# Token normalisation by rows sent round instead of transposes, and new orders in chunk 0, in an RWKV layer on eight cores

**Profile.** The page is one execution under the profiler, slowest core; times in us unless marked ns, Lnnn a source line. Parts: engine busy times, 40 slices in busy tenths (PEclk is TensorE's granted clock), DMA queues, the critical chain, the costliest instruction groups (busy, mean ns, idle before and its releaser), DMA issues.

```text
span 3016.3 us, 43283 instructions; the slowest of 8 cores (3003.1 to 3016.3 us)
## 1 busy us (share of the span) xinstructions
PE 2855.7 (95%) x14086; PEld 1274.1 (42%) x14086; DVE 1962.5 (65%) x2814; ACT 1454.2 (48%) x1903; POOL 50.4 (2%) x80
## 2 busy tenths in 40 slices
PE   3555999999999999999999999999999999999999
PEld 1222444444444444444444444444444444444444
DVE  6787577483857748485674848567483856748382
ACT  1566173552726356272634627264462726446271
POOL 1001110000000000000000000000000000000000
PEclk9777999999999999999999999999999999999999
DMA  9674783433525243352524335152433515344341
GB/s 249 181 224 149 159 210 95 146 114 102 157 74 161 84 144 116 101 161 68 161 86 144 116 99 168 61 163 92 132 124 98 171 53 164 96 124 117 97 120 46
DMA packets 191036, 386.51 MB, mean 128 GB/s; under 512 B 21089, under 2 KB 21218, under 8 KB 190818
## 3 DMA queue, kind: packets, MB, share of 16 engines
q1 hardware_dynamic: 176450, 346.25, 37.5%
q0 software_dynamic: 10064, 20.72, 4.1%
q10 hardware_dynamic: 4304, 16.78, 1.7%
HBM read 350.89 MB, written 48.23 MB: 132 GB/s over the span
## 4 chain that ended last, share of the span: by engine, by line
PE 88%; DMA 4%; DVE 3%; SPq 2%; issue 2%; ACT 1%; POOL 0%; DVEq 0%; ACTq 0%; POOLq 0%
PE PA L367 28%; PE PA L348 27%; PE PV L431 7%; PE PK L306 7%; PE PA L306 7%; PE PV L306 7%; DMA xg<-w_wpj 2%; SPq L1103 2%; DMA stg<-w_wfc 1%; PE PA L354 1%; PE PA L413 1%; PE PA L376 1%; PE PA L316 1%; PE PK L298 1%; DVE pm L653 1%
## 5 line engine op out<-in xcount | busy, mean ns | idle before, releaser
L348 PE MATMUL PA<-xn_ct,ring 128*128 128x512 bf16 x4096 | 924.0, 383 | 59.5 <-DVE ring L706 56.1
L367 PE MATMUL PA<-wpj,h 128*128 128x512 bf16 x4000 | 883.9, 379 | 0.5 <-ACT h L900 0.5
L348 PEld LDWEIGHTS PA<-xn_ct,ring 128*128 128x128 bf16 x4096 | 401.1, 98 | 562.4 <-issue 83.7
L367 PEld LDWEIGHTS PA<-wpj,h 128*128 128x128 bf16 x4000 | 390.0, 98 | 476.0 <-issue 8.8
L865 ACT ACTIVATE xg<-PA,scl 128x512 f32<-128x512 f32 x128 | 86.3, 686 | 761.5 <-PE PA L376 752.5
L635 DVE TENSOR_TENSOR xg<-xg,PV 128x512 f32<-128x512 f32 x128 | 87.9, 687 | 440.4 <-PE PV L431 353.3
L580 DVE TENSOR_TENSOR_SCAN ext<-vw,ext,PK 128x512 f32<-128x512 f32 x128 | 164.0, 1281 | 303.7 <-PE PK L306 285.0
L900 ACT ACTIVATE h<-PA,vec,scl 128x512 bf16<-128x512 f32 x512 | 356.6, 776 | 1.6
L900 ACT ACT_TABLE_LOAD x128 | 164.2, 1283 | 237.1 <-PE PA L354 236.1
L306 PE MATMUL PA<-xr,ring 128*128 128x512 bf16 x1024 | 225.2, 381 | 24.2 <-DVE xr L552 24.2
L306 PE MATMUL PK<-xk,ring 128*128 128x512 bf16 x1024 | 243.2, 380 | 0.0
(11 more groups left out here) (111 smaller groups left out, 2397.5 us busy)
## 6 DMA issues: line engine op xcount, KB each, us to landing
ring<-wfc_s SPq DMA_DIRECT2D x480, 256.0 KB, 2.9
xg<-xd SPq DMA_DIRECT2D x128, 256.0 KB, 2.8
y<-xg SPq DMA_DIRECT2D x128, 256.0 KB, 2.0
xld<-xd SPq DMA_DIRECT2D x62, 512.0 KB, 4.3
ring<-wr_s SPq DMA_DIRECT2D x112, 256.0 KB, 4.9
ring<-wk_s SPq DMA_DIRECT2D x112, 256.0 KB, 2.9
ring<-wv_s SPq DMA_DIRECT2D x112, 256.0 KB, 2.9
stg<-w_wfc SPq DMA_DIRECT2D x8, 2048.0 KB, 41.8
```

What stands on the lines that cost most here:

```text
L348: t = e.matmul(p, w[:, cb * 128:(cb + 1) * 128], xn_ct[:, o:o + 512], start=(cb == 0), stop=False)
L367: e.matmul(p, h[:, fb * 512 + tb * 128:fb * 512 + (tb + 1) * 128], wpj[:, o:o + 512], start=(fb == 0), stop=False)
```

**Timings so far.**

| what | value |
|---|---|
| time, median of 3 runs | 3011.47 us (3011.41 to 3013.53) |
| the profiled execution: time, span | 3018.07 us, 3016.3 us |
| TensorE busy | 2855.7 us, 95% |
| VectorE busy | 1962.5 us, 65% |
| ScalarE busy | 1454.2 us, 48% |
| token transposes, 512 | 36.2 us of TensorE |
| normalise, of 128x1024 | 0.808 us each |
| subtraction in mix, of 128x512 | 0.685 us each |
| the three other operations in mix | 0.75 us each |

**Computes.**

```python
xn = _layernorm(x, axis=-1)                 # x: (16, 4096, 1024) f32
xx = jnp.pad(xn, ((0,0),(1,0),(0,0)))[:, :-1, :]          # the token before
xk = xn * time_mix_k + xx * (1 - time_mix_k)              # also xv, xr
k, v, r = xk @ Wk.T, xv @ Wv.T, xr @ Wr.T                 # 1024 x 1024 each
s = (sigmoid(r) * wkv(time_decay, time_first, k, v)) @ Wo.T   # wkv: a scan over time
h = gelu(xn @ q(W_fc).T + b_fc + 2 * (xn @ A_fc.T) @ B_fc.T)  # 1024 -> 4096, rank 16
f = h @ q(W_proj).T + b_proj + 2 * (h @ A_proj.T) @ B_proj.T  # 4096 -> 1024
return x + s * silu(f)      # q: round to 8 bits by the largest weight of the tensor
```

**Modification.** Chunks 0 and 1 keep the transposes. From chunk 2 on the host also passes `xt`, the tokens with channels first. The statistics are taken as before; one f32 product turns the 12 columns of means, variances and inverse deviations (`mvr`) into 12 rows, VectorE copies them to `mt`, GpSimd's queue writes them to DRAM (`tok`, five small writes), waits, and reads them back broadcast to 128 partitions (`mb`, `rb`). VectorE's `spread` subtracts and multiplies each block of channels, eight per chunk, each followed by its mix. In chunk 0 the orders of VectorE's and ScalarE's work are changed, two casts wait, and a store of cast slabs moves from chunk 1's start into chunk 0's last outputs.

```diff
+    xt = din("xt", [NCH * C, TC])
# TensorE
                     for db in range(8):
                         expand(i, db)
                         key_value(i, db)
+                    if i + 1 < NCH:
+                        e.wait_ge(v_ag, 4 * i + 8)
+                        e.wait_ge(a_rs, 2 * i + 4)
+                        e.wait_ge(v_e1, 8 * i + 7)
+                        e.transpose(PK[0:12, 0:128], mvr[:, :], s_eyef[:, :]
+                                    ).then_inc(pe_ms, 1)
                     project(i, 0)
-                    if i + 1 < NCH:
-                        turn(i + 1, 0)
-                        turn(i + 1, 1)
                     middle2(i)
                     project(i, 1)
-                    if i + 1 < NCH:
-                        turn(i + 1, 2)
-                        turn(i + 1, 3)
# VectorE
+                def spread(c, cb):
+                    k = 8 * (c - 2) + cb
+                    raw = xraw[:, cb % 4 * 512:(cb % 4 + 1) * 512]
+                    e.wait_ge(q_xt[cb % 4], 16 * (2 * (c - 2) + cb // 4 + 1))
+                    if cb == 0:
+                        e.wait_ge(q_mb, 32 * (c - 1))
+                        e.wait_ge(pe_fc, 8 * c)
+                        e.wait_ge(v_pv, c + 1)
+                    e.tensor_tensor(raw, raw, mb[:, :], ALU.subtract).then_inc(v_xs, 1)
+                    e.wait_ge(v_xs, k + 1)
+                    e.tensor_tensor(xn_ct[:, cb * XW + 2:cb * XW + 514], raw, rb[:, :],
+                                    ALU.mult).then_inc(v_xt, 1)
...
                         if db > 0:
                             wkv_tail(i, db - 1)
+                        if ahead and db == 7:
+                            e.wait_ge(pe_ms, i)
+                            if i > 1:
+                                e.wait_ge(q_tok, 80 * (i - 1))
+                            e.tensor_copy(mt[:, :], PK[0:12, 0:128]).then_inc(v_mt, 1)
                         wkv_back(i, db)
-                        if ahead:
-                            if db == 1:
-                                normalise(i + 1, 0)
-                                normalise(i + 1, 1)
-                                previous(i + 1)
-                            if db == 3:
-                                stats(i + 1, 2)
-                                stats(i + 1, 3)
-                            if db == 5:
-                                normalise(i + 1, 2)
-                                normalise(i + 1, 3)
+                        if ahead and db == 1:
+                            previous(i + 1)
+                            stats(i + 1, 2)
+                            stats(i + 1, 3)
                     wkv_tail(i, 7)
                     for g in range(8):
+                        if ahead and g == 0:
+                            for cb in range(2):
+                                spread(i + 1, cb)
+                                mix(i + 1, cb)
                         final(i, g)
-                        if ahead and 1 <= g <= 4:
-                            mix(i + 1, 2 * g - 2)
-                            mix(i + 1, 2 * g - 1)
+                        if ahead and 1 <= g <= 6:
+                            spread(i + 1, g + 1)
+                            mix(i + 1, g + 1)
# GpSimd's queue, for c from 2 on
+                    for cb in range(4):
+                        raw(cb)
+                    e.wait_ge(v_mt, c - 1)
+                    for n in range(4):
+                        e.dma_start(out=t[0:1, n * 128:(n + 1) * 128], in_=mt[2 * n:2 * n + 1, :]
+                                    ).then_inc(q_tok, 16)
+                    e.dma_start(out=t[1:2, :].rearrange("one (t p) -> (one t) p", p=128),
+                                in_=mt[8:12, :]).then_inc(q_tok, 16)
+                    e.wait_ge(q_tok, 80 * (c - 1))
+                    if c > 2:
+                        e.wait_ge(v_xt, 8 * (c - 2))
+                    e.dma_start(out=mb[:, :], in_=t[0:1, :].broadcast_to([128, TC])
+                                ).then_inc(q_mb, 16)
+                    e.dma_start(out=rb[:, :], in_=t[1:2, :].broadcast_to([128, TC])
+                                ).then_inc(q_mb, 16)
+                    for cb in range(4, CB):
+                        raw(cb)
# chunk 0: VectorE
-                    if s < 6:
-                        largest_transit(s)
                     if s >= 2:
                         largest_proj(s - 1)
...
+                    if s < 6:
+                        largest_transit(s)
# chunk 0: ScalarE
-                        stage_proj(db)
                         if db < 6:
                             pass_pair(db)
+                        stage_proj(db)
...
-                    for fb in range(4 * db, 4 * db + 4):
-                        gelu(0, fb)
                     if db < 6:
                         for fb in range(4 * db + 8, 4 * db + 12):
                             quotient_fc(fb)
+                    for fb in range(4 * db, 4 * db + 4):
+                        gelu(0, fb)
+                inverse(0, 7)
                 for tb in range(4):
                     turned(1, tb)
-                inverse(0, 7)
# chunk 0: GpSimd's casts, and the store of chunk 1's cast slabs on SyncE
                 for db in range(8):
+                    if db == 1:
+                        e.wait_ge(v_pm, 8)
                     cast_slab(slab_k(0, db), w_wk, db)
...
-                        for db in range(8):
-                            keep_cast(slab_r(1, db), wr_s, db)
...
+                        if i == 0 and g >= 4:
+                            for db in (2 * g - 8, 2 * g - 7):
+                                keep_cast(slab_r(1, db), wr_s, db)
```

More of the change, by code:

```diff
@@ L127, in scratch @@
         return nc.dram_tensor(name, shape, BF16, kind="Internal").ap()
+    tok = nc.dram_tensor("tok", [4, TC], F32, kind="Internal").ap()
     wk_s = scratch("wk_s", [C, C]); wv_s = scratch("wv_s", [C, C])
@@ L147, in build_nc @@
         ring = sb("ring", [128, RING * 1024], BF16)
+        mb = sb("mb", [128, 512])
+        rb = sb("rb", [128, 512])
         xg = sb("xg", [128, 5 * 512])
@@ L166, in build_nc @@
         st = sb("st", [128, 48])
-        mv = sb("mv", [128, 8])
-        rs = sb("rs", [128, 4])
+        mvr = sb("mvr", [128, 12])
+        mt = sb("mt", [12, 128])
         car = sb("car", [128, 24])
@@ L179, in build_nc @@
         h = sb("h", [128, FB * 512], BF16)
+        mv, rs = mvr[:, 0:8], mvr[:, 8:12]
         xres, gt = xg[:, 0:1536], xg[:, 1536:2560]
@@ L183, in build_nc @@
         e1, ab, ee = terms_f[:, 0:512], terms_f[:, 512:1536], terms_f[:, 1536:2048]
+        xraw = xnn[:, :].bitcast(F32)
         def place(n, count=1):
@@ L200, in sem @@
             return ctx.enter_context(nc.semaphore("sem_" + name))
-        pe_small = sem("pe_small"); pe_T = sem("pe_T")
+        pe_small = sem("pe_small"); pe_ms = sem("pe_ms"); v_mt = sem("v_mt"); pe_T = sem("pe_T")
         pe_mid = sem("pe_mid"); pe_w = sem("pe_w"); pe_fc = sem("pe_fc")
@@ L214, in build_nc @@
         v_scale = sem("v_scale"); v_inv = sem("v_inv"); v_qd = sem("v_qd")
-        v_fq = sem("v_fq"); v_tr = sem("v_tr"); v_q1 = sem("v_q1"); v_bs = sem("v_bs")
+        v_xs = sem("v_xs"); v_xt = sem("v_xt"); v_fq = sem("v_fq"); v_tr = sem("v_tr"); v_q1 = sem("v_q1"); v_bs = sem("v_bs")
         v_st = sem("v_st"); v_ag = sem("v_ag"); v_xn = sem("v_xn")
@@ L229, in build_nc @@
         q_pj = [sem(f"q_pj{s}") for s in range(1, 8)]
-        q_tr = sem("q_tr")
+        q_tr = sem("q_tr"); q_tok = sem("q_tok"); q_mb = sem("q_mb")
+        q_xt = [sem(f"q_xt{s}") for s in range(4)]
         q_rr = [sem(f"q_rr{s}") for s in range(5)]
@@ L266, in build_nc @@
         car3 = car[:, :].rearrange("p (db a) -> p db a", a=3)
-        mv3 = mv[:, :].rearrange("p (t two) -> p t two", two=2)
+        mv3 = mv.rearrange("p (t two) -> p t two", two=2)
         oe, qe, pe_ = ext[:, 0:513], ext[:, 513:1026], ext[:, 1026:1539]
@@ L312, in middle @@
                     for cb in range(CB):
-                        if i > 0 and cb == 0:
-                            e.wait_ge(a_T, 4 * (i + 1))
+                        if i == 1 and cb == 0:
+                            e.wait_ge(a_T, 8)
+                        if i > 1:
+                            e.wait_ge(v_xt, 8 * (i - 2) + cb + 1)
                         o = cb * XW + 2
@@ L331, in key_value @@
                         e.wait_ge(v_scale, 1)
+                    if i >= 2 and db == 0:
+                        e.wait_ge(v_mt, i - 1)
                     if db >= 2 or i > 0:
@@ L505, in stats @@
                     if c > 0:
-                        e.wait_ge(v_xn, m - 3)
+                        if c <= 2:
+                            e.wait_ge(v_xn, m - 3)
+                        else:
+                            e.wait_ge(pe_ms, c - 2)
                         e.wait_ge(a_lv, 2 * c - 2 + tb // 2 + 1)
@@ L519, in normalise @@
                         e.wait_ge(v_fq, 6)
```

(67 more changed lines are left out.)

**Predicted.** TensorE, busy 95% of the span from chunk 1 to the end, was taken to set the time. The terms summed as 3011.5 - 26 + 3 - 9 - 1 = 2978 us; predicted 2979 us, 8 times in 10 between 2964 and 2998.

**Effect.** The kernel now needs 1.5% less time.

The changed kernel takes 2967.74 us (median), where the kernel before took 3011.47 in the runs beside it; the ratio is 0.9853 (95% interval 0.9831 to 0.9876), about 44 us faster.

What follows compares the result with a forecast made beforehand.

Steps and rivals of the forecast that it cites:

- Transposes out, one product in: 26 us: TensorE's queue, chunks 2 to 15: transposes worth 29.7 us leave, one product of 0.26 us replaces them, saving about 26 us.
- VectorE takes the added work in idle time: Chunks 2 to 15: VectorE loses 14 x 4 normalisations of 0.81 us, gains 14 x 16 operations of about 0.69 us, where idle.
- Late chunks, 3 us, because the road of the means just fits: First gate product at 1550 us against TensorE's need at 1550.7; some 3 us charged in all for late chunks.
- The strongest way to be slower, rows that land too late: Broadcast rows land some 6 us later, TensorE stands about 5 us in 14 chunks: about 3045 us; slower by over 0.2%, 0.08.
- Chunk 0, 9 us, and the earlier store, 1 us: Moving the transit's reduction hides about 18 us, 9 counted; earlier store of cast slabs returns up to 3 us, 1 counted.

**Why the prediction was right, and what in it was mis-sized.**

The prediction was 2979 us, and the kernel took 2967.7. The part in the steady chunks came out as forecast; the part in chunk 0 was about half of what it should have been, and the total stayed in the range, 3.7 us above its lower end, only because the range was wide enough for that.

The main cause of the gain is that the token transposes left TensorE, which is without a gap from chunk 1 on: eleven of the 14 chunk periods from chunk 1 on went from 176.71 to 175.03 us, and over the eight cores the 14 periods are 25.0 us shorter (median) than with the orders of chunk 0 changed and the transposes kept. That kernel took 2992.2 us and the whole change 2967.7, so by the times the new token road is worth 24.4 us. The orders of chunk 0 and the moved store gave the other 18.4 us (3010.5 to 2992.2).

- *Transposes out, one product in: 26 us.* Right to within 2 us. I took two blocks of 1.06 us; they held the queue for 0.99 and 0.89. I put the product in their place at 0.26 us; it cost 0.20. That is 1.68 us in each of 14 chunks, 23.5 us. Another 1.3 us, which I had not counted, came from short waits of TensorE for GELU in two chunks, which are gone.
- *VectorE takes the added work in idle time.* Right. Its busy time grew from 1962.5 to 2079.6 us, and TensorE waits for none of it on the slowest core.
- *Late chunks, 3 us, because the road of the means just fits.* Mis-sized: it was nothing on the slowest core and 0.4 us on one other. Several terms of the road were off, against each other. VectorE's copy of the turned means comes 5.1 us after the last value product, not 2.5. But from copy to use the road takes 9.4 us where I had 14: GpSimd issues a small write in 0.49 us, not in the 0.9 that I took from its cast loads; the writes land in 1.5 us, not 2.6; the broadcasts in 3.4 to 3.5, not 5.0. So in the chunk looked at the first gate product ends 2.65 us ahead of TensorE's need, where I had it end just at it. That the errors left room and not a stall was luck.
- *The strongest way to be slower, rows that land too late.* It did not happen, but it is near. With the small writes made twice the road grew by 4.25 us in the chunk looked at, TensorE stood in every one of the 14 chunks (30.8 us), and the kernel took 3005.0 us: most of the gain was gone. I reckoned with the standing alone; the clock after it took 10.4 us more.
- *Chunk 0, 9 us, and the earlier store, 1 us.* This is the term that was mis-sized: 18.4 us by the times. I credited VectorE's new order, by which the transit's reduction hides behind others, and capped it by VectorE's load. In fact VectorE's 12.0 us of waits for that load went because ScalarE now issues the transit load ahead of the larger stage load: with VectorE's old order put back the kernel took 2969.2 us, with both old orders 2974.7. So this pair is worth 7.0 us. I had not priced the rest: the last inverse ahead of the copies and the quotients ahead of GELU, put back, cost 4.8 us (2972.6); without the wait that holds the casts until the stages are reduced it was 2.5 us more (2970.3). As to the store: before, TensorE waited 0.4 to 3.0 us for the first slab of chunk 1 on every core; with all new orders and the old transposes one core of eight did (1.7 us), and after none.

The load that is issued first on ScalarE's queue landed in 7.7 us (median), and in 11.8 us before, when it was issued second. The Trainium skill, "DMA: Bandwidth & Descriptors", section "Queues, rings and completion order", says that each DMA engine consumes the descriptors of a ring in their order; these two landing times agree with it.

What stays open is how the chunk-0 parts split to the microsecond. Their single effects by the times (7.0, 4.8 and 2.5, and 0.4 to 3 for the store) make most of the 18.4, but the smaller are near the scatter: the kernel before itself took 3010.5 to 3011.9 us in the runs beside the several kernels. A second ruler agrees in order. The first product of chunk 1, in the median of the eight cores, starts at 334.0 us in the changed kernel; at 341.0 with both old orders around the transit, 337.3 with the GELUs and the copies back in their old places, 336.2 with the casts not held, and 334.6 with VectorE's old order alone. Three kernels with the same orders of chunk 0 (the changed one, the one with the transposes kept, the one with the doubled writes) gave 332.2 to 334.0, so about 2 us of it is scatter. Not tried were VectorE's new order with ScalarE's old one, the moved store by itself, and the inverse apart from the quotients.

**What to carry to other kernels.**

Where one engine is without a gap, moving layout work off its queue pays what that work held of the queue (here 0.99 and 0.89 us, where the rows showed 1.06 each), provided the data that replaces it arrives before the first waiting consumer: trace that road from its last input to the consumer, and say how many microseconds it has to spare. Where a loop waits for a load, look first at its place in the issuing queue; giving it the first place here did what the reordering of its consumer was meant to do. A chunk period of a gapless engine is the best ruler: cut the span at the same instruction of a first and last chunk, and the steady part and the start are told apart before any run. Then look at each period: here dividing the whole by 14 would have given 1.92 us for an effect of 1.68, as three periods held other waits.

**What the runs showed of the hardware that I had not expected.**

- A long stall cost more than its length. In the lengthened road TensorE stood 3.78 us in one chunk; the granted clock of the next 3 us was 0.50 (1.2 GHz), eight products took 3.57 in place of 1.89 us and the following projection 8.22 in place of 7.07. After a stall of 1.57 us the clock stayed at 1.00.
- A product of 128 columns in f32, with 12 stationary columns, shows 0.27 us; the next product starts 0.11 us after it, and counting the slower start of the products behind it, it took 0.20 us of the queue.
- GpSimd issues a write of 0.5 KB in 0.49 us, and it lands 1.5 us later; a broadcast of 256 KB to 128 partitions lands in 3.4 to 3.5 us. The Trainium skill, "DMA: Bandwidth & Descriptors", section "Anatomy of one DMA — SWDGE (gpsimd) path", gives about 2.0 us and the bytes at 436 GB/s for such a DMA; by it I would estimate 2.0 and 2.6 us. Here the small one is faster and the broadcast slower, and the measurement decides.
- The road is tight enough to slip now and then: with ScalarE's orders of GELU and inverse put back, one chunk on the slowest core was 2.9 us late, and with VectorE's order put back one chunk on one core 4.4 us. Both times it was chunk 1, where the road is used first; why it is late there was not followed up.
